# GpSimd's queue for most of the first stacks, work moved to the stage boundaries, and a mask by key

### Which function is being tuned?

```python
ct_q = x @ Wd_q_w + Wd_q_b                       # first latents
ct_kv = x @ Wd_kv_w + Wd_kv_b
query = heads(ct_q @ Wu_q_w + Wu_q_b) + heads(_rope(ct_q @ Wq_r_w + Wq_r_b, cos, sin))
key = heads(ct_kv @ Wu_k_w + Wu_k_b) + heads(_rope(x @ Wk_r_w + Wk_r_b, cos, sin))
value = heads(ct_kv @ Wu_v_w + Wu_v_b)
x = _layernorm(x + (softmax(query @ key.T / scale) @ value) @ Wo_w + Wo_b)
k, v = ctx @ W1.T + b1, ctx @ W2.T + b2          # context products, ctx: 154 rows
scores = jnp.where(mask[:, None, :, :] == 0, NEG, (x @ W0.T + b0) @ k.T / sqrt(dk))
x = _layernorm(x + (softmax(scores) @ v) @ W3.T + b3)
probs = softmax(x @ choice_w.T)                  # then top 256 tokens of each expert
out = _layernorm(x + experts(x, probs))
```

### Which lines change?

- First stacks: SyncE issues the three loads of part 0 of the even dimensions for each of the four operands (12), GpSimd the other nine (36). The mask, the residual and the later weights are loaded only when all these have landed.
- Self to cross: the first query latent is computed ahead of the heads' transposes, and x of the next batch is loaded after three head groups of the self stage.
- Cross to self: the context products stand ahead of the heads' transposes; their values go through ScalarE, and GpSimd adds the bias. Only the first half of x2 is transposed before the next self stage opens; six "st" steps come next, then the second half ("x2T late"), a "smax" step, a "st" step and the logits.
- 24 instead of 16 "ahead" maxima of the next batch run in the cross stage.
- A copy of the mask transposed on the host is loaded and turned into a bias as well. It goes into a cross score bank by one matmul of 512 columns, instead of 4 of 128 columns (the 16 of 128 columns for the banks of the last 26 keys).
- The closing of a stage no longer waits for the last values to be taken.

```diff
-CONTEXT = [("kx", "A"), ("vx", "D"), ("vxr", "D")]
+CONTEXT = [("kx", "A"), ("vx", "A"), ("vxr", "A")]
...
-EACH = Plan(OUT_SELF + LATENTS + HALF_Q + TURNED + HALF_X + HALF_Q + KEYS + VALUES + HALF_X,
-            OUT_CROSS + CONTEXT + ROUTING)
+FIRST = Plan(FRONT, CONTEXT)
+EACH = Plan(LATENTS[:1] + OUT_SELF + LATENTS[1:] + HALF_Q + TURNED + HALF_X + HALF_Q + KEYS + VALUES + HALF_X,
+            CONTEXT + OUT_CROSS + ROUTING_EACH)
 LAST_PLAN = Plan(OUT_SELF + TURNED + HALF_X * 2, OUT_CROSS + ROUTING)
...
@@ -118,6 +119,10 @@
         return before + (self.plan.taken(engine, upto) + START)
 
     def bank(self, idx):
+        if self.plan is EACH and self.plan.items[idx][0] in ("x2T late", "lg"):
+            return LATE_BANK
+        if self.plan is EACH and self.plan.items[idx][0] == "x2T":
+            return NORM_BANK + idx - self.nth("x2T")
         around = self.plan.around[idx]
...
 
-AHEAD = SM_SELF // NG
+AHEAD = 3 * SM_SELF // NG // 2
+AHEAD_FIRST = SM_SELF // NG
 COUNT_FROM, COUNT_EVERY = 3, 4
 COUNT_BANK = 3
...
     for n, what in ((13, ("context", 3)), (11, ("context", 2)), (9, ("context", 1)), (8, ("context", 0)),
                     (7, ("values", 3)), (6, ("values", 2)), (4, ("values", 1)), (2, ("values", 0))):
         opening.insert(n, what)
-    return opening + [step for step in schedule_next()
-                      if step[0] != "logits" and not (step[0] == "smax" and step[1] < ahead)]
-
-
+    return opening + [step for step in schedule_next(AHEAD_FIRST) if not (step[0] == "smax" and step[1] < ahead)]
+
+
+OPENING = ([("st", n) for n in range(6)] + [("x2T late", 0), ("x2T late", 1)]
+           + [("smax", AHEAD), ("st", 6), ("logits", 0)])
 ORDER_SELF = schedule_first()
-ORDER_NEXT = counts_in_tail(schedule_next())
+ORDER_NEXT = counts_in_tail(schedule_next(AHEAD, OPENING))
 ORDER_CROSS = schedule(SM_CROSS // NG, ST_CROSS // NG, 18, TURN_CROSS)
 
...
 
-                wait_apart(sp, s_st, (b - 1) * ST_ALL + ST_SELF)
+                wait_apart(sp, s_st, (b - 1) * ST_ALL + ROOM_FREE * (ST_SELF // NG))
                 sp.dma_start(xTf[:, :, :], a["xT"][bass.ds(b * D, D), :].rearrange("(c p) n -> p c n", p=P)
...
                 stack, which, s = (kst, 1, s_kf) if name == "k" else (qst, 0, s_qf)
-                for part in range(3):
-                    if part < 2:
-                        sp.wait_ge(s_ft, 4 * j + 2 * part + 1)
-                    else:
-                        sp.wait_ge(s_evp, FIRST_AT.taken("P", FIRST_AT.nth(name, 4 * half + 2) + 1))
-                    for t, term in enumerate(TERMS):
-                        if term[which] == part:
-                            sp.dma_start(stack[t:KQ:C * len(TERMS), :, half * N:(half + 1) * N],
-                                         first_parts[2 * j][:, part, :]).then_inc(s[half], 16)
+                sp.wait_ge(s_ft, 4 * j + 1)
+                for t, term in enumerate(TERMS):
+                    if term[which] == 0:
+                        sp.dma_start(stack[t:KQ:C * len(TERMS), :, half * N:(half + 1) * N],
+                                     first_parts[2 * j][:, 0, :]).then_inc(s[half], 16)
...
                     sp.wait_ge(s_ms, 1)
                     load_ones()
-            wait_apart(sp, s_kf[1], 96, s_ko[1], 96)
+            for half in range(HALVES):
...
 
             def mask_bias(b):
-                wait_apart(pool, s_mi, b * 16 + 16)
-                pool.tensor_scalar(maskb[:, :, 0:SK], mask_i[:, :, :], 0.0, MASKED, ALU.is_equal,
+                wait_apart(pool, s_mi, b * 32 + 32)
+                pool.tensor_scalar(maskb[:, :, :], mask_i[:, :, :], 0.0, MASKED, ALU.is_equal,
+                                   ALU.mult).then_inc(s_mask, 1)
+                pool.tensor_scalar(mask_by_key[:, :], mask_by_key_i, 0.0, MASKED, ALU.is_equal,
                                    ALU.mult).then_inc(s_mask, 1)
 
...
                 if more:
                     split_max(b + 1, 0, 0, own, range(1))
+                if more:
+                    split([(b + 1, 8)])
                 rsqrt(b, 1)
                 if more:
-                    split([(b + 1, 8)])
+                    bias_context(b + 1)
                     split_max(b + 1, 0, 0, own, range(1, 2))
                     mask_bias(b + 1)
...
                 stack, which, s = (kst, 1, s_ko) if name == "k" else (qst, 0, s_qo)
-                for part in range(3):
+                for part, c in ((0, 1), (1, 0), (1, 1), (2, 0), (2, 1)):
                     if part < 2:
-                        pool.wait_ge(s_ft, 4 * j + 2 * part + 2)
+                        pool.wait_ge(s_ft, 4 * j + 2 * part + c + 1)
                     else:
-                        pool.wait_ge(s_evp, FIRST_AT.taken("P", FIRST_AT.nth(name, 4 * half + 3) + 1))
+                        pool.wait_ge(s_evp, FIRST_AT.taken("P", FIRST_AT.nth(name, 4 * half + 2 + c) + 1))
                     for t, term in enumerate(TERMS):
                         if term[which] == part:
-                            pool.dma_start(stack[len(TERMS) + t:KQ:C * len(TERMS), :, half * N:(half + 1) * N],
-                                           first_parts[2 * j + 1][:, part, :]).then_inc(s[half], 16)
-
-            def bias_context():
-
-                pool.wait_ge(s_eva, FIRST_AT.taken("A", FIRST_AT.nth("vxr") + 1))
+                            pool.dma_start(stack[c * len(TERMS) + t:KQ:C * len(TERMS), :, half * N:(half + 1) * N],
+                                           first_parts[2 * j + c][:, part, :]).then_inc(s[half], 16)
+
+            def bias_context(b):
...
             def rest_of_batch(b, more):
                 at = Place(EACH if more else LAST_PLAN, b)
+                if more:
+                    latent(at, "ctq", 0)
                 heads_in_place(at, "oT")
                 if more:
-                    latents(at)
+                    latent(at, "ctq", 1)
+                    latent(at, "ctkv", 0)
+                    latent(at, "ctkv", 1)
                 for n in range(4):
                     half, chunk = divmod(n, 2)
...
+                    part1(at, (b + 1, 8))
+                    context_values(at)
+                    context_rest(at)
                 heads_in_place(at, "oxT")
                 if more:
-                    parts(at, [(b + 1, 8)])
-                turned_half(at, "x2T")
-                if not more:
+                    part2((b + 1, 8))
+                    copy_item(at, at.nth("x2T", 1), xT[:, 1, 0:N])
+                else:
+                    turned_half(at, "x2T")
                     logits_exp(at)
-                else:
+                if more:
                     attention(b + 1, 0, 0, ST_SELF, ORDER_NEXT, BANKS_NEXT, SCALE_SELF, NUMBER[b + 1, 8] + 1, at)
 
...
                         maximum(b + 1, 0, 0, n, False, False)
+                    elif what == "x2T late" and n == 0:
+                        copy_item(at, at.nth("x2T late", 0), xT[:, 0, N:S])
...
                 if more:
-                    context_values(at)
-                turned_half(at, "x2T")
-                if more:
+                    copy_item(at, at.nth("x2T", 0), xT[:, 0, 0:N])
                     attention(b + 1, 0, 0, ORDER_NEXT, False, at)
                 else:
+                    turned_half(at, "x2T")
                     shift_logits(at)
                     softmax_experts(b)
...
 
-            def turn_normalised(at, b, name, n):
-
-                for k in range(4):
+            def turn_late(at, b, chunk):
+
+                idx = at.nth("x2T late", chunk)
+                if chunk == 0:
+                    pe.wait_ge(s_ave, b * 2 * NG)
+                    pe.wait_ge(s_ln, b * 2 * T)
+                else:
+                    wait_taken(at, "D", idx)
+                for t in range(4):
+                    ins = pe.transpose(PS[:, LATE_BANK, t * P:(t + 1) * P], z[:, 4 + t, chunk * P:(chunk + 1) * P],
+                                       ident[:, :])
+                ins.then_inc(s_item, 1)
+
+            def turn_normalised(at, b, name, n, upto=4):
+
...
                             pe.wait_ge(s_qx[g * G // 8 * HALVES + half], b * 96 + 96)
                         pe.wait_ge(s_kx, b * 192 + 192)
-                        if b == 0:
...
-                            pe.wait_ge(s_ne, b * 2 * NG + 1 + START)
+                            taken_upto(at, at.nth("x2T", 1) + 1)
                         maximum(b, n0, n, cross)
                         if order in (ORDER_AHEAD, ORDER_LAST) and n in (1, 3):
                             for i in (2, 3):
                                 subtract(at, b, i, n // 2)
                     elif what == "ahead":
                         maximum(b + 1, 0, n, False)
+                    elif what == "x2T late":
+                        turn_late(at, b, n)
                     elif what == "logits":
                         logits(at)
                     elif what == "next turn":
```

(118 more changed lines are left out.)

21 lines of the change are left out of this document (11 added, 10 removed).

### What does the profiler show before the change?

One profiled execution on the slowest core, in us unless ns is written; L12 is line 12 of the kernel. 1 busy time (PEld: TensorE's weight loads), 2 busy tenths in 40 slices (PEclk: granted clock), 3 DMA queues, 4 the chain that ended last, 5 costly groups with the idle time before them and its releaser, 6 DMA issues. The chain is left out here.

```text
span 1721.8 us, 26084 instructions
## 1 busy us (share of the span) xinstructions
PE 1548.9 (90%) x9230; PEld 744.1 (43%) x9230; DVE 1236.4 (72%) x2558; ACT 862.7 (50%) x1611; POOL 404.0 (23%) x529
## 2 busy tenths in 40 slices
PE   7599998898999988989999889899997888999996
PEld 2222324444222244442222444422224436888875
DVE  5588854786988867968888588688885655664444
ACT  3177774443677744437777434377773341111111
POOL 5220000611200006112000161120000212666764
PEclk9699999998999999999999999999998898999998
DMA  6400000452200004532000045320000224555595
GB/s 186 126 14 2 2 1 29 140 123 67 77 1 2 2 28 140 123 69 75 1 1 2 29 140 123 70 74 1 2 1 10 67 69 120 109 112 96 119 264 137
DMA packets 100862, 118.47 MB, mean 69 GB/s; under 512 B 20349, under 2 KB 90749, under 8 KB 99581
## 3 DMA queue, kind: packets, MB, share of 16 engines
q1 hardware_dynamic: 85820, 95.81, 19.4%
q0 software_dynamic: 13920, 19.68, 6.5%
q10 hardware_dynamic: 992, 1.32, 0.2%
HBM read 65.62 MB, written 31.09 MB: 56 GB/s over the span
## 5 line engine op out<-in xcount | busy, mean ns | idle before, releaser
L1193 ACT ACTIVATE pT<-banks 128x512 f32<-128x512 f32 x1184 | 652.3, 599 | 282.8 <-PE banks L2067 163.9
L1512 DVE TENSOR_REDUCE nmf<-banks 128x1 f32<-128x1024 f32 x512 | 601.8, 1219 | 109.0 <-PE banks L1985 108.0
L2067 PE MATMUL banks<-qst,kst 99*128 99x512 bf16 x1024 | 343.8, 386 | 6.3 <-DVE nmf L1512 6.3
L1985 PE MATMUL banks<-kst,qst 96*128 96x512 bf16 x1024 | 310.8, 385 | 30.5 <-DMA qst<-oT 18.4
L2103 PE MATMUL banks<-pT,V 128*32 128x512 f32 x2048 | 274.4, 607 | 15.5 <-ACT oT L1181 12.3
L2067 PEld LDWEIGHTS banks<-qst,kst 99*128 99x128 bf16 x1024 | 95.9, 97 | 275.9 <-ACT pT L1193 172.8
L928 POOL CAST nmp<-nmf 128x16 bf16<-128x16 f32 x64 | 12.6, 197 | 767.6 <-issue 701.5
L1985 PEld LDWEIGHTS banks<-kst,qst 96*128 96x128 bf16 x1024 | 94.5, 99 | 150.4 <-DVE nmf L1512 44.7
L1364 ACT ACTIVATE kst<-banks 128x512 f32<-128x512 f32 x64 | 38.1, 597 | 206.3 <-PE banks L2427 193.4
L980 POOL DMA_INDIRECT acc_rows<-kst,tok_s x62 | 100.2, 1617 | 41.4 <-issue 16.5
L1477 DVE STREAM_TRANSPOSE head_blocks<-oT 128x512 f32<-128x512 f32 x64 | 45.1, 705 | 79.0 <-ACT oT L1181 74.5
(11 more groups left out here) (255 smaller groups left out, 2147.4 us busy)
## 6 DMA issues: line engine op xcount, KB each, us to landing
qst<-q_parts SPq DMA_DIRECT2D x36, 256.0 KB, 5.0
kst<-k_parts SPq DMA_DIRECT2D x36, 256.0 KB, 7.6
qst<-in_w SPq DMA_DIRECT2D x16, 512.0 KB
qxs<-in_w SPq DMA_DIRECT2D x16, 512.0 KB
qst<-oT SPq DMA_DIRECT2D x60, 128.0 KB, 2.4
qxs<-oT SPq DMA_DIRECT2D x48, 128.0 KB, 2.4
xb<-in_x SPq DMA_DIRECT2D x4, 1024.0 KB, 7.2
x_rows<-z SPq DMA_DIRECT2D x4, 1024.0 KB, 9.0
```

Of the source, the lines that this page charges most:

```text
L1193: act.activation(pT[:, n % RING_P, :], PS[:, banks[what, n], :], ACT.Exp, scale=scale).then_inc(s_ex, 1)
L1512: dve.tensor_reduce(nmf[:, m % 2, j, t:t + 1], scores.rearrange("p a n -> p (a n)"), AX.X, ALU.max, negate=True).then_inc(s_smu, 1)
L1985: ins = pe.matmul(pair[:, half, :], qst[0:KQ, h, t * P:(t + 1) * P], kst[0:KQ, h, half * N:(half + 1) * N], start=True, stop=True)
L2067: ins = pe.matmul(ps, kst[0:KM, head, kc * P:(kc + 1) * P], qst[0:KM, head, cols], start=True, stop=True)
```

### What were the times without the change?

| what | before |
|---|---|
| median time of 3 runs | 1719.69 us |
| the profiled execution: time, span | 1723.61 us, 1721.8 us |
| busy: TensorE, VectorE, ScalarE, GpSimd | 1548.9 us (90%), 1236.4 us (72%), 862.7 us (50%), 404.0 us (23%) |
| granted TensorE clock, mean | 0.955 |
| exponentials (L1193), 128x512, mean | 599 ns |
| maxima of the self stage (L1512), 128x1024, mean | 1219 ns |
| mask matmuls of 128 columns (L2071), x512 | 54.0 us, mean 231 ns |

### What was predicted before the run?

The prediction took TensorE, busy 90% of the span, to bound the kernel. Its terms, 11 (opening) + 5 (self to cross) + 13 (cross to self) + 6 (maxima) + 4 (mask) = 39 us, gave about 1681 us, range 1660 to 1702 us.

### Faster or slower?

New time over old: 0.9821, so faster.

The changed kernel takes 1693.44 us, the median of 4 runs (1688.52 to 1695.94 us), against 1722.45 us (4 runs, 1719.07 to 1726.42 us). The ratio is 0.9821, with a 95% interval of 0.9803 to 0.9840: 31 us less by the ratio, 28 to 34 us by the interval (29 us between the two medians).

A forecast was written before the change was run, and what follows sets the result against it.

The forecast's parts named there:

- the opening: Start to first scores: with SyncE's share of 48 loads cut from 24 to 12, scores start some 11 us earlier.
- the way from cross to self: Cross-to-self boundaries: context products fill a 2.37 us gap, six scores wait less; 4.5 us each, 13 us for three.
- the eight extra maxima: Early self stage: maxima moved ahead remove a stretch VectorE paces, about 2 us each, 6 us.
- Self to cross: Self-to-cross boundaries: first latent product fills most of a 2.48 us gap, 1.7 us for each of three, 5 us.
- Mask by key: Cross score banks: one mask matmul replaces small ones, perhaps 0.25 us for each of 32, half hidden: 4 us.
- The rival: Cross stages paced by VectorE: extra maxima cost 29 us, self stages return some 10; 1726 us, no separate chance given.

### Why the time fell, and where the prediction was right and wrong

The prediction said 1681 us, a fall of 39 us in five terms; the measured time is 1693.4 us, and the fall 31 us. Direction and range held, the terms did not: the opening and the way from cross to self were forecast 11 us too high each, and the eight extra maxima 9 to 11 us too low. That these misses nearly cancel, so that the sum still lies in the range, is luck.

**Main cause: 24 instead of 16 row maxima of the next self stage are made in the cross stage before it.** With 16 put back alone the kernel took 1712.8 us, 17.4 us more by the ratios. In a second pair of kernels, where the second half of the transposes stands ahead of the first scores again as it did before the change, 24 against 16 was worth 14.8 us. The schedule places a maximum every 1.5 scores until it has caught up with a steady one in every 2. With 16 ahead this catching up lasts 36 scores, nine rounds of four scores and eight "av" matmuls, and in most of them VectorE (1.22 us a maximum) sets the pace: a round took 3.57 us early in the stage before the change, and 2.84 us after it. With 24 there is nothing to catch up. In the second pair the nine rounds took 31.3 us with 16 ahead and 26.2 us with 24, and began 2.1 us sooner with 24. The self stages were 7.5 and 10.0 us shorter with 24 than with 16 in the two pairs, and the cross stages, where VectorE has idle time left behind the last masked maximum, gave back 3.4 and 4.3 us. The prediction had the mechanism, that a stretch in which VectorE sets the pace goes away, and sized it at 2 us for each of three batches, 6 us. It measured 15 to 17 us. The step that failed is that size: the nine rounds, some 5 us of them saved, were not counted.

**The opening: 11 us forecast, none found.** The step was that SyncE's issue of 1.26 us a load holds the first scores. The scores started at 59.7 us before and 62.9 us after. With the 48 loads of the first batch's stacks split evenly between SyncE and GpSimd again, SyncE issued until 61.2 instead of 52.1 us, and the scores moved from 62.9 to 63.7 us; the time went from a ratio of 0.9821 to 0.9806, no difference that can be told. With three quarters of the loads on GpSimd's queue, the DMA engines were busy 0.97 of the time from 38 to 52 us, and SyncE took 2.03 us to issue each of its loads. The prediction had named the shared DMA engines as the reason for no more than 11 us; nothing was left. The Trainium skill ("DMA: Bandwidth & Descriptors", section "Issuing engines are not separate DMA queues") states that transfers interleave on the same 16 engines whichever engine starts them, and that issuing from several saves only the time it takes to issue. The trace agrees: 9.2 us of issue saved, 0.8 us of start. That the scores wait for transfers is shown for the changed kernel, where the last landing comes 10.8 us after SyncE's last issue, and one of GpSimd's loads took 21.3 us to land. Why it takes so long, at a DMA share of 0.43, is not shown. With the even split the scores started 2.4 to 2.5 us after SyncE's last issue, so there its loads were the last, and whether their issue or the transfers held them is open too. Kernels with the same opening code started their scores at anything from 59.9 to 62.9 us, so neither the 3.2 us between before and after nor the 0.8 us is a sure difference. The rule that the mask, the residual and the later weights wait for all 48 loads was not put back.

**Self to cross: 5 us forecast, 8.8 measured.** The prediction counted 1.7 us of product moved into the gap of 2.48 us at each of three boundaries. With the product behind the output again the kernel took 1703.95 us. The term missed the clock: before, TensorE idled 2.48 us and then ran its 16 transposes in 3.29 us, at a granted clock of 0.58; with the product in the gap, they took 1.96 us at 1.00, and the granted clock from there to the cross scores was 1.00 instead of 0.94 to 0.97. The Trainium skill ("TensorE: Matmul & The Clock Gate", section "What's actually happening") has the array at half its 2.4 GHz by default and at the full clock when it is kept busy; the rows agree, with 3.29 against 1.96 us for the same transposes. Such a gap does not always cost the clock: at the end of two of the four cross stages of the kernel before, TensorE idled 2.37 us and then ran its transposes in 1.94 us, at 1.00. What makes the difference is open.

**Cross to self: 13 us forecast for context products and early scores; about 2 found for the early scores, none seen for the products.** The prediction counted 4.5 of 6.4 us of gaps for each of three boundaries. That step failed. The gaps belong to a chain on VectorE and GpSimd (residual sum, statistics, 1/sqrt, normalisation) that runs from the heads' transposes to those of the second half. At the second boundary it takes 16.2 us before and 16.3 us after, though the context products are gone from it; before, VectorE's 0.41 us of values stood behind its end as well. The context products had lain inside it, at 755.0 to 758.0 us, where they did not make it longer. In their new place they fill the gap of 2.37 us but last 3.1 us, and the heads' transposes start 0.8 us after the heads are ready (742.21 against 741.39 us). The early scores, six by key that no longer wait for the second half, do use idle time: without them the kernel took 1695.03 us, 2.2 us more, within the overlap of the intervals. With 16 ahead and no early scores, but the context products where the change puts them, the self stages took 216.2 us in the mean against 215.7 us before the change, and the first three cross stages 77.8 against 78.4 us. The context products were not put back alone.

**Mask by key: 4 us forecast, 2.6 measured**, with overlapping intervals. One matmul of 512 columns for 16 small ones saves 0.12 us a bank, not 0.25. The small ones for different row groups had run side by side: four of them take 0.23 us before the next matmul starts, which would make 0.92 us for 16, and the 16 with their four score matmuls took 0.76 us. Of the 5.0 us by which the last cross stage shrank, the mask is at most some 1.5 us: it took 72.8 us with the small matmuls back, but also 72.8 us in one kernel that kept the large ones. The rest stays open: the profile before has stops of TensorE of the kind "issue" between 1399.3 and 1404.2 us, and in every later profile, whatever was put back, the stage took 71.3 to 72.8 us. That the closing of a stage no longer waits for the last values was not put back either.

The rival, that the eight extra maxima cost the cross stages 29 us, did not come true: they cost 3.4 to 4.3 us for each of three, since VectorE was busy for only 10.86 of the last 19.15 us of a cross stage before, and for 17.06 of the last 20.15 us now.

### What carries over to other kernels?

Where two engines share a stage, count the rounds in which the second one sets the pace, and start its work early enough in the stage before, where it idles: eight maxima moved gave 5 us a batch. Before filling a gap, follow the chain that ends it: work taken out of a stretch that waits for another engine anyway buys nothing, and work put ahead of the chain's next step delays it. A gap of TensorE can also cost a slow clock behind it, so a product put there may gain more than its own length: 8.8 us for 5 us of product here. Read the granted clock behind the gap first, for gaps of the same length were followed by either clock.

### What did the runs show of the hardware?

- Moving a quarter of a burst of 48 loads (128 KB each, from 128x512 bf16 tiles into the stacks) from SyncE to GpSimd changed how long each issue took on SyncE (1.20 us with the even split, 2.03 us without) and hardly when the first scores could start (63.7 and 62.9 us).
- Behind idle times of 2.4 to 2.5 us the same 16 transposes took 3.29 or 3.54 us at the end of the second self stage, and 1.94 us at the end of its cross stage. With six early scores and then five maxima in one run, with gaps of 0.5 to 0.9 us between them, the granted clock was 0.80 over the next 25 us; without the early scores it was 1.00 over the same stretch.
- Sixteen small mask matmuls that fill four row groups of a bank cost only 0.12 us more than one of 512 columns.
